# Sorting the rows of combined weight chunks with GpSimd copies, and a scatter in 64-row halves

## The chip, the cores and the metric

The kernel runs on one core of a Trainium2 chip. The core has five engines that run their own instruction streams and wait for each other by semaphores: TensorE (PE) multiplies, VectorE (DVE) and ScalarE (ACT) work elementwise and read TensorE's results out of PSUM, GpSimd (POOL) works elementwise on SBUF, and SyncE (SP) here only issues transfers (DMA). The metric is the device time of one execution in microseconds, lower is better.

## The reference

Four blocks update x, a float32 array of 256 rows (nodes) by 512, each on a layer norm of x and each added to x: a graph propagation of five steps, a mixture of 16 experts of which each row uses its top two, two relational graph layers, and a second, small mixture of experts. The two blocks that the change touches:

```python
# experts: for each expert e, with ce the weight of the row for it (0 for most)
hid = silu(x @ wg) * (x @ wu)          # 512 -> 1024
acc = acc + ce[:, None] * (hid @ wd)   # 1024 -> 512
...
# relational layer, twice; basis is 30 x 512 x 512, att 2 x 30
w = einsum('rb,bio->rio', att, basis)              # two 512 x 512 matrices
gate = sigmoid(x_j @ gate_w[r, :, 0]);  msgs[r] = gate[:, None] * x_j @ w[r]
agg = segment_sum(where(edge_type == 0, msgs[0], msgs[1]), row, 256)
h = agg + x @ root + bias
```

All of it is float32. The basis matrices of the two layers are 64 MB, the weights of the 16 experts 96 MB.

## The kernel before

**The weights w.** Each layer's basis is read in eight chunks of 64 input rows (4 MB each, `basis_chunk`). A chunk is combined by TensorE (`combine`): four groups of eight basis matrices times four residues j of the input row, 16 products with 32 stationary columns each; product j writes the PSUM rows 32j to 32j+31, first 16 rows of relation 0, then 16 of relation 1. The chunk stands in PSUM bank 3 or 4 as 128 rows by 512 outputs, but not in the order in which the later product wants its rows. So ScalarE copies it into `wstage` (`stage`), TensorE multiplies it by the 128 x 128 permutation `regroup` (`regroup`), and ScalarE copies the product into `wcomb` (`keep`). The bank is free for the next combination after `keep`, which counts `wcopied`. Twelve chunks (eight of layer 1, four of layer 2) go this way ahead of the experts. The other four, the late chunks, are loaded and combined after them (`combine_late`, `regroup_late`, `late_stage`, `late_keep`), since their place in `wcomb` holds other data until then.

**The edge loop.** While the chunks of layer 1 stream in, TensorE also adds up the edges into a 256 x 256 matrix in bank 0 (`edges`: six bf16 products for 128 edges, from one-hot rows that VectorE writes and ScalarE scales). One turn is one combination, one permutation product and eight such groups.

**The middle.** Then come the first block's matrix V, its transposes, five steps of four products, the second layer norm, the router and the choice of rows, with combinations 9 to 12 between them. SyncE issues the next transfers as the combinations free the `ring` slots (`combined`).

**The experts.** For each expert the gate, up and down matrices (2 MB each) are loaded into six slots of `ring`, two experts at a time; SyncE waits for `up_done` and `down_done` of the expert two before. TensorE computes gate and up with 64 stationary columns (64 rows of x, gathered), two products side by side for the two halves of 512 hidden columns; ScalarE and VectorE make `hid`; TensorE transposes it and multiplies by down. Each half of the partitions of bank 4 gets the sum over its own half of the hidden columns, for all 512 outputs. ScalarE copies it to `y`; `scatter` multiplies it by `ST`, whose rows 64 to 127 repeat the 64 slots, so that a product of 128 rows adds the two halves and puts them at their rows of x: one product of 512 columns for each of the two tiles, into banks 0 and 1. The scatter of an expert runs within the next one. VectorE adds bank 0 to tile 0 of x when the last tile-0 product is done (`tile_0_scattered`), bank 1 after the last one.

**The tail.** In each relational layer TensorE does root products, a late chunk, the sums over edges (`YT`, 64 products with 32 stationary columns, copied by ScalarE in four parts), and the adds of YT times `wcomb`, 16 products of 512 columns. `by_chunk` and `by_row` are the views of a row by which VectorE and ScalarE write the gated x (`gx`) in the order of the chunks. The bias loads are issued by GpSimd after the last edge count. GpSimd has nothing else to do but two memsets at the start.

## Time and profile before

| | us |
|---|---|
| median of 3 runs | 519.43 |
| lowest, highest | 515.61, 520.59 |
| the profiled execution, as timed | 519.25 |
| its span in the trace | 517.5 |

| engine | busy us | share of the span | instructions |
|---|---|---|---|
| TensorE | 479.0 | 93% | 2679 |
| VectorE | 192.6 | 37% | 644 |
| ScalarE | 140.4 | 27% | 281 |
| GpSimd | 2.8 | 1% | 8 |

The profile is one execution, recorded on the chip. The span runs from the first to the last instruction. A float32 product is recorded as two matrix instructions, so counts of rows are twice those of the code. A TensorE row that is booked busy can hold short waits, since the ends of its instructions are modelled; what an instruction waited for stands in brackets behind it. The granted clock (PEclk) is the share of 2.4 GHz that TensorE got. The mean is 0.987.

### The profile page before, as it was taken

To read this page: it belongs to the slowest core of one execution; us is meant where nothing else is said; L and a number is where in the kernel's file an instruction comes from. 1 tells how busy PE (TensorE), PEld (TensorE's weight loads), DVE (VectorE), ACT (ScalarE), POOL (GpSimd) and SP (SyncE) were. 2 spreads that over 40 slices of the span, in tenths; PEclk is the share of its full clock that TensorE was granted. 3 is DMA by queue.
4 is the path that set the end of the run, shared out by engine and by line. 5 is a ranking of instruction groups with operands and counts; after the bars stand their busy time and mean duration, and the time that the engine had idled before them with its cause. 6 is when DMAs were issued, how large, how long until landed. Compare 5 with 4: busy or idle time off the path is not lost.

```text
span 517.5 us, 7571 instructions
## 1 busy us (share of the span) xinstructions
PE 479.0 (93%) x2679; PEld 222.0 (43%) x2679; DVE 192.6 (37%) x644; ACT 140.4 (27%) x281; POOL 2.8 (1%) x8
## 2 busy tenths in 40 slices
PE   0898899999788999999999999999999789999987
PEld 0644555643432344444344443344443235435442
DVE  3783554443660242242423324242242350310362
ACT  2577787620023111110111111111111232023040
POOL 1000000000000000000000000000000000000000
PEclk9999999999889999999999999999999899999998
DMA  5989999999969999999999999999999999700001
GB/s 187 422 356 424 420 422 423 419 419 417 370 248 398 404 400 400 399 401 405 403 400 400 400 403 405 403 400 400 400 403 407 422 417 406 219 0 1 0 2 41
DMA packets 52885, 176.79 MB, mean 342 GB/s; under 512 B 7912, under 2 KB 9064, under 8 KB 44672
## 3 DMA queue, kind: packets, MB, share of 16 engines
q1 hardware_dynamic: 51952, 175.76, 86.3%
q0 software_dynamic: 160, 0.52, 0.3%
q10 hardware_dynamic: 752, 0.23, 0.2%
q8 instruction: 14, 0.23, 0.2%
q14 instruction: 7, 0.06, 0.0%
HBM read 175.97 MB, written 0.52 MB: 341 GB/s over the span
## 4 chain that ended last, share of the span: by engine, by line
PE 80%; DMA 8%; DVE 6%; SPq 3%; ACT 2%; issue 1%; DVEq 0%
PE bank L916 76%; DMA ring<-in_L_gnn_basis_dram 7%; SPq L360 1%; PE bank L1112 1%; DMA ew<-in_edge_weight_dram 1%; SPq L357 1%; PE bank L923 1%; DVE area L894 1%; ACT area L436 1%; SPq L301 1%; DVE h L604 1%; DVE stat L599 1%; PE bank L1058 1%; DVE atts L658 0%; DVE hT L611 0%
## 5 line engine op out<-in xcount | busy, mean ns | idle before, releaser
L916 PE MATMUL bank<-ring,area 128*64 128x512 f32 (+1 forms) x784 | 180.8, 598 | 4.8 <-issue 2.6
L916 PE MATMUL bank<-area 128*128 128x256 bf16 (+2 forms) x612 | 111.8, 331 | 10.5 <-ACT area L436 10.4
L916 PEld LDWEIGHTS bank<-ring,area 128*64 128x64 f32 (+1 forms) x784 | 59.5, 139 | 106.4 <-issue 104.8
L916 PEld LDWEIGHTS bank<-area 128*128 128x128 bf16 (+1 forms) x612 | 66.6, 114 | 64.7 <-issue 42.3
L916 PE MATMUL bank<-ring,attw 128*32 128x512 f32 x512 | 60.7, 616 | 8.0 <-DMA ring<-in_L_gnn_basis_dram 6.4
L436 ACT ACTIVATE area<-area,edge 128x256 bf16<-128x256 bf16 x128 | 52.0, 494 | 14.0 <-DVE area L640 14.0
L787 DVE TENSOR_TENSOR area<-area,bank 128x512 f32<-128x512 f32 x16 | 11.0, 688 | 82.7 <-PE bank L916 82.7
L758 DVE TENSOR_SCALAR area<-iota_b,edge 128x256 bf16<-128x256 bf16 x64 | 18.1, 283 | 62.3 <-PE bank L916 60.6
L916 PEld LDWEIGHTS bank<-ring,attw 128*32 128x32 f32 x512 | 15.7, 113 | 45.9 <-issue 36.6
L638 DVE TENSOR_SCALAR area<-iota_b,edge 128x256 bf16<-128x256 bf16 x64 | 18.2, 284 | 30.5 <-PE bank L916 30.4
L916 PE MATMUL bank<-wcomb,area 128*128 128x512 f32 x64 | 28.0, 592 | 0.0
L514 ACT COPY area<-bank 128x512 f32<-128x512 f32 x16 | 9.4, 586 | 60.7 <-PE bank L916 60.7
L506 ACT ACTIVATE area<-bank 128x512 f32<-128x512 f32 x16 | 9.6, 597 | 55.8 <-PE bank L916 55.8
L759 DVE TENSOR_SCALAR area<-iota_b,edge 128x256 bf16<-128x256 bf16 x64 | 21.8, 341 | 0.0
L640 DVE TENSOR_SCALAR area<-iota_b,edge 128x256 bf16<-128x256 bf16 x64 | 21.8, 341 | 0.0
L916 PE MATMUL bank<-wstage,const 128*128 128x512 f32 x32 | 18.5, 662 | 0.9 <-ACT wstage L442 0.9
L916 PEld LDWEIGHTS bank<-wcomb,area 128*128 128x128 f32 x64 | 12.1, 190 | 14.8 <-issue 14.3
L639 DVE TENSOR_SCALAR area<-iota_b,edge 128x256 bf16<-128x256 bf16 x64 | 17.9, 280 | 0.0
L916 PEld LDWEIGHTS bank<-area,h 128*128 128x128 f32 x128 | 15.5, 192 | 3.8 <-issue 3.6
L495 ACT COPY area<-bank 128x512 f32<-128x512 f32 x8 | 4.7, 587 | 45.7 <-PE bank L916 45.7
L916 PE MATMUL bank<-area,h 128*128 128x128 f32 x128 | 15.6, 275 | 0.0
L500 ACT COPY area<-bank 128x512 f32<-128x512 f32 x8 | 4.7, 586 | 39.7 <-PE bank L1058 39.7
(160 smaller groups left out, 314.6 us busy)
## 6 DMA issues: line engine op xcount, KB each, us to landing
ring<-in_L_gnn_basis_dram SPq DMA_DIRECT2D x64, 1024.0 KB, 13.6
ring<-in_L_ffn_gate_w_dram SPq DMA_DIRECT2D x16, 2048.0 KB, 15.1
ring<-in_L_ffn_up_w_dram SPq DMA_DIRECT2D x16, 2048.0 KB, 19.1
ring<-in_L_ffn_down_w_dram SPq DMA_DIRECT2D x16, 2048.0 KB, 17.5
root<-in_L_gnn_root_dram SPq DMA_DIRECT2D x2, 1024.0 KB, 20.0
wcomb<-in_L_gnn_gate_w_dram SPq DMA_DIRECT2D x2, 512.0 KB, 16.3
ring<-in_L_ffn_W_dram SPq DMA_DIRECT2D x1, 1024.0 KB
ring<-in_L_ffn_W_dram SPq DMA_DIRECT2D x4, 256.0 KB
```

The costliest lines, as they stand in the source:

```text
L301: sp.dma_start(ring[:, slots[g // 2], g % 2 * 4 * H:(g % 2 + 1) * 4 * H].rearrange("p (j o) -> p j o", j=4), rows[:, bass.ds(c * 4, 4), :] ...
L357: sp.dma_start(gate_w[:, l], g_d.rearrange("r n a -> r (n a)").unsqueeze(0) .broadcast_to([P, 2, H])).then_inc(ld_gates[l], 16)
L436: ins = act.mul(onehot[:, k, 2 + m], onehot[:, k, 1], edge[:, 4 + m, bass.ds(ch, 1)])
L506: act.activation(sg, bank[2][:], ACT.Silu).then_inc(silu_done, 1)
L514: act.copy(y[q], bank[4][:]).then_inc(y_copied, 1)
L638: dve.tensor_scalar(onehot[:, b, 1], iota_b[:], col[1], None, ALU.is_equal)
L639: dve.tensor_scalar(onehot[:, b, 0], iota_b[:], col[0], None, ALU.is_equal)
L640: dve.tensor_scalar(onehot[:, b, 2], iota_b[:], col[1], col[4], ALU.is_equal, ALU.mult).then_inc(onehot_ready, 1)
L758: dve.tensor_scalar(count_onehot[:, k, 0], iota_b[:], col[1], None, ALU.is_equal)
L759: dve.tensor_scalar(count_onehot[:, k, 1], iota_b[:], col[0], col[2], ALU.is_equal, ALU.mult).then_inc(count_ready, 1)
L787: dve.tensor_tensor(hid[q], sg, bank[3][:], ALU.mult).then_inc(hid_ready, 1)
L916: return pe.matmul(out, lhsT, rhs, start=start, stop=stop, skip_group_check=True)
```

## The change

The permutation product, its bank and its copy go. ScalarE still stages a chunk into `wstage`. GpSimd then makes five copies (`separate`): the whole 128 rows into `wcomb`, and after a wait for that one, four copies of 16 rows each from the neighbouring block of 32 over it. For that the combination writes the two relations in swapped order for odd j: `attw` holds a third block of 16 columns, a copy of the second relation's ahead of the first's, and `combine` takes two neighbouring blocks of it. Rows end up in another order than before, and `by_chunk` and `by_row` follow it; VectorE writes `gx` of relation 0 in two pieces a tile. A bank is now free after `stage`, and the two halves of `wstage` are free after GpSimd's copies.

The down product is split by output columns: each half of the partitions sums over all 1024 hidden columns, for 256 outputs. `y` is 256 wide, and the scatter is four products of 64 rows and 256 columns an expert. Banks 0 and 1 are one tensor `moe` that holds output halves; VectorE waits for all of the last scatter before it adds either tile. The constant `regroup` is no longer loaded.

```diff
-        attw = [sb(f"attw{l}", [P, BG, 2, 16]) for l in range(2)]
+        attw = [sb(f"attw{l}", [P, BG, 3, 16]) for l in range(2)]
...
-        y = [area[:, 4352 + 512 * q:4864 + 512 * q] for q in range(2)]
+        y = [area[:, 4352 + 512 * q:4608 + 512 * q] for q in range(2)]
...
         def by_chunk(row):
-            return row.rearrange("p (c i j) -> p i c j", c=WC, j=4)
+            return row.rearrange("p (m j i) -> p m j i", j=2, i=16)
 
         def by_row(row):
-            return row.rearrange("p (i c j) -> p i c j", c=WC, j=4)
+            return row.rearrange("p (i m j) -> p m j i", j=2, i=16)
...
+            def separate(c, q, done, n):
+
+                pool.tensor_copy(wcomb[:, c], wstage[:, q]).then_inc(wfilled, 1)
+                pool.wait_ge(wfilled, c + 1)
+                for w in range(4):
+                    other = 32 * (w ^ 1)
+                    ins = pool.tensor_copy(wcomb[32 * w:32 * w + 16, c], wstage[other:other + 16, q])
+                ins.then_inc(done, 1)
+                pool.wait_ge(done, n)
+
+            for n in range((WC + EARLY) // 2):
+                for q in range(2):
+                    pool.wait_ge(wstaged[q], n + 1)
+                    separate(2 * n + q, q, wcopied[q], n + 1)
+
+            def separate_late(n):
+                pool.wait_ge(late_staged, n + 1)
+                pool.wait_ge(glog_done, NT * (n // 2 + 1))
+                separate(WC + EARLY + n, n % 2, late_copied, n + 1)
+
+            separate_late(0)
             pool.wait_ge(counted, NE)
             for l, b_d in enumerate((bias1_d, bias2_d)):
                 pool.dma_start(bias[l][:], b_d.unsqueeze(0).broadcast_to([P, H])).then_inc(ld_bias, 16)
+            for n in range(1, NLATE):
+                separate_late(n)
...
                 act.wait_ge(combined[q], n + 1)
+                wait(act, wcopied[q], n)
                 act.copy(wstage[:, q], bank[3 + q][:]).then_inc(wstaged[q], 1)
-
-            def keep(q, n):
-                act.wait_ge(regrouped[q], n + 1)
-                act.copy(wcomb[:, bass.ds(n * 2 + q, 1), :].rearrange("p a n -> p (a n)"),
-                         bank[3 + q][:]).then_inc(wcopied[q], 1)
...
-                act.copy(y[q], bank[4][:]).then_inc(y_copied, 1)
+                act.copy(y[q], bank[4][:, 0:HALF]).then_inc(y_copied, 1)
...
             def late_stage(n):
                 act.wait_ge(late_combined, n + 1)
-                act.copy(wstage[:, 0], bank[4][:]).then_inc(late_staged, 1)
-
-            def late_keep(n):
-                act.wait_ge(late_regrouped, n + 1)
-                act.copy(wcomb[:, WC + EARLY + n], bank[4][:]).then_inc(late_copied, 1)
+                wait(act, late_copied, n - 1)
+                act.copy(wstage[:, n % 2], bank[4][:]).then_inc(late_staged, 1)
...
-                dve.tensor_tensor(attw[l][:], cst("diag16").unsqueeze(1).unsqueeze(1).broadcast_to([P, BG, 2, 16]),
-                                  atts[:, l].unsqueeze(3).broadcast_to([P, BG, 2, 16]), ALU.mult).then_inc(attw_ready, 1)
+                diag = cst("diag16").unsqueeze(1).unsqueeze(1)
+                link(dve.tensor_tensor(attw[l][:, :, 1:3], diag.broadcast_to([P, BG, 2, 16]),
+                                       atts[:, l].unsqueeze(3).broadcast_to([P, BG, 2, 16]), ALU.mult))
+                dve.tensor_copy(attw[l][:, :, 0], attw[l][:, :, 2]).then_inc(attw_ready, 1)
...
-                    dve.tensor_scalar(by_chunk(gx[:, 0, t]), by_row(h[:, t]), gates[:, 2 * t:2 * t + 1], None,
-                                      ALU.mult).then_inc(gx_ready, 1)
+                    for j in range(2):
+                        ins = dve.tensor_scalar(by_chunk(gx[:, 0, t])[:, :, j], by_row(h[:, t])[:, :, 1 - j],
+                                                gates[:, 2 * t:2 * t + 1], None, ALU.mult)
+                    ins.then_inc(gx_ready, 1)
...
-                        ins = mm(acc[32 * j:32 * j + 32, :], attw[l][:, g].rearrange("p r i -> p (r i)"),
+                        ins = mm(acc[32 * j:32 * j + 32, :], attw[l][:, g, j % 2:j % 2 + 2].rearrange("p r i -> p (r i)"),
...
                 pe.wait_ge(basis_loaded[q], (n + 1) * 16 * BASIS_DMAS)
-                wait(pe, wcopied[q], n)
+                wait(pe, wstaged[q], n)
                 combine(l, (2 * q, 2 * q + 1), bank[3 + q]).then_inc(combined[q], 1)
-
-            def regroup(q, n):
-
-                pe.wait_ge(wstaged[q], n + 1)
-                mm(bank[3 + q][:], cst("regroup"), wstage[:, q], True, True).then_inc(regrouped[q], 1)
...
-            def scatter_tile(t, e, q):
+            def scatter(e, q):
+
                 pe.wait_ge(y_copied, e + 1)
-                return mm(bank[t][:], ST[q][:, t * P:(t + 1) * P], y[q], False, False)
-
-            def scatter(e, q, last=False):
                 for t in range(NT):
-                    ins = scatter_tile(t, e, q)
-                    if last and t == 0:
-                        ins.then_inc(tile_0_scattered, 1)
+                    for f in range(2):
+                        half = slice(64 * f, 64 * f + 64)
+                        ins = mm(bank[f][:, t * HALF:(t + 1) * HALF], ST[q][half, t * P:(t + 1) * P], y[q][half], False, False)
                 ins.then_inc(scattered, 1)
...
-                for c in range(HC):
+                for k in range(2 * HC):
+                    at = k % HC * P + k // HC * 64
                     for f in range(2):
-                        ins = mm(bank[4][64 * f:64 * f + 64, :], hidT[q][:, c * P + 64 * f:c * P + 64 * f + 64],
-                                 ring[:, d, (f * HC + c) * H:(f * HC + c + 1) * H], c == 0, c == HC - 1)
+                        ins = mm(bank[4][64 * f:64 * f + 64, 0:HALF], hidT[q][:, at:at + 64],
+                                 ring[:, d, k * H + f * HALF:k * H + (f + 1) * HALF], k == 0, k == 2 * HC - 1)
...
             def combine_late(n):
                 pe.wait_ge(late_loaded[n], 16 * BASIS_DMAS)
-                wait(pe, late_copied, n)
+                wait(pe, late_staged, n)
                 combine(1, LATE[n], bank[4]).then_inc(late_combined, 1)
...
-                regroup_late(2 * l)
                 combine_late(2 * l + 1)
...
-                regroup_late(2 * l + 1)
-
...
+                for q in range(2):
+                    pe.wait_ge(wcopied[q], (WC + EARLY) // 2)
```

Three places in the order of instructions. The first is TensorE between the router and the first expert, before (`attw1` is the stationary of layer 2; a row is line, operation, output and inputs, columns, and in brackets the semaphores):

```order
L916 MATMUL bank7<-rwT,hT 128x16 x7
L916 MATMUL bank4<-wstage,const 128x512 [waits wstaged1]
L916 MATMUL bank3<-ring,attw1 32x512 [waits wcopied0,basis_loaded0]
L916 MATMUL bank3<-ring,attw1 32x512 x15
L916 MATMUL bank7<-small,const 128x16 [waits mask_ready]
L916 MATMUL bank7<-small,const 128x16 x2
```

And the same place with the change:

```order
L933 MATMUL bank7<-rwT,hT 128x16 x7
L933 MATMUL bank3<-ring,attw1 32x512 [waits wstaged0,basis_loaded0]
L933 MATMUL bank3<-ring,attw1 32x512 x15
L933 MATMUL bank7<-small,const 128x16 [waits mask_ready]
L933 MATMUL bank7<-small,const 128x16 x2
```

The permutation product is gone, and the combination waits for the stage copy of its bank instead of the copy into `wcomb`.

The second place is TensorE in the tail, from the last root products of a layer to the adds. Before:

```order
L916 MATMUL bank6<-root,hT 128x512 x3
L916 MATMUL bank4<-wstage,const 128x512 [waits late_staged]
L916 MATMUL bank4<-ring,attw1 32x512 [waits late_copied,late_loaded1]
L916 MATMUL bank4<-ring,attw1 32x512 x15
L916 MATMUL bank0<-CT,area 32x256 [waits counted,gx_ready]
```

With the change:

```order
L933 MATMUL bank6<-root,hT 128x512 x3
L933 MATMUL bank4<-ring,attw1 32x512 [waits late_staged,late_loaded1]
L933 MATMUL bank4<-ring,attw1 32x512 x15
L933 MATMUL moe<-CT,area 32x256 [waits counted,gx_ready]
L933 MATMUL moe<-CT,area 32x256 x31
```

Between root and combination nothing is left; the second permutation product of the layer, ahead of the adds, is gone in the same way. The third place is GpSimd's queue around the first late chunk, which before held only the two bias loads here:

```order
L408 COPY wcomb<-wstage 128x512 [waits glog_done,late_staged,wcopied1]
L412 COPY wcomb<-wstage 16x512 [waits wfilled]
L412 COPY wcomb<-wstage 16x512 x3
L429 DMA bias<-in_L_gnn_bias_dram 128x512 [waits counted,late_copied]
L429 DMA bias<-in_L_gnn_bias_dram 128x512
L408 COPY wcomb<-wstage 128x512 [waits glog_done,late_staged]
```

The bias loads now stand behind the copies of the first late chunk and ahead of those of the second.

## Rows read from the trace of the kernel before

**Rows 1.** The page: GB/s moved in 40 slices of 12.9 us.
```profile
GB/s 187 422 356 424 420 422 423 419 419 417 370 248 398 404 400 400 399 401 405 403 400 400 400 403 405 403 400 400 400 403 407 422 417 406 219 0 1 0 2 41
```

**Rows 2.** Stretches: span, PE, PEld, DVE, ACT, POOL busy; PEclk, DMA share, GB/s.
```profile
60.00:80.00 20.00, 19.99 (x166) 11.94 (x165) 10.65 (x48) 15.47 (x37) 0.00 (x0) 1.00 1.02 423
...
360.00:380.00 20.00, 19.66 (x100) 8.45 (x98) 6.80 (x18) 2.85 (x5) 0.00 (x0) 1.00 1.03 403
```

**Rows 3.** Timeline of the edge loop: start, us, engine, line, what, [idle before].
```profile
65.82 0.16 PEld L916 LDWEIGHTS bank<-ring,attw 128*32 128x32 f32 x8 [0.29 <-DMA ring<-in_L_gnn_basis_dram]
65.82 3.64 PE L916 MATMUL bank<-ring,attw 128*32 128x512 f32 x32
...
69.39 1.12 PE L916 MATMUL bank<-wstage,const 128*128 128x512 f32 x2
...
70.35 5.40 PE L916 MATMUL bank<-area 128*128 128x256 bf16 x48
...
75.73 0.16 PEld L916 LDWEIGHTS bank<-ring,attw 128*32 128x32 f32 x8 [0.26 <-DMA ring<-in_L_gnn_basis_dram]
```

**Rows 4.** Transfers issued in 160 to 175 us, then in 360 to 376: us to landing.
```profile
ring<-in_L_ffn_up_w_dram SPq DMA_DIRECT2D x1, 2048.0 KB, 16.7
...
ring<-in_L_ffn_up_w_dram SPq DMA_DIRECT2D x1, 2048.0 KB, 19.4
```

**Rows 5.** Timelines at the end of the experts: SP issue, PE.
```profile
368.56 2.70 SPq L326 DMA_DIRECT2D ring<-in_L_ffn_up_w_dram  x1
...
389.77 7.09 PE L916 MATMUL bank<-ring,area 128*64 128x512 f32 x32
...
408.53 5.03 PE L916 MATMUL bank<-ring,attw 128*32 128x512 f32 x32 [2.66 <-DMA ring<-in_L_gnn_basis_dram]
```

**Rows 6.** Timeline of the middle.
```profile
109.13 1.12 PE L916 MATMUL bank<-wstage,const 128*128 128x512 f32 x2
...
110.53 1.02 PE L916 MATMUL bank<-wstage,const 128*128 128x512 f32 x2
110.80 0.69 DVE L694 COPY area<-bank 128x512 f32<-128x512 f32 x1 [1.23 <-PE bank L1005]
111.54 3.70 PE L916 MATMUL bank<-h,area 128*128 128x512 f32 x8
...
140.97 2.05 PE L916 MATMUL bank<-wstage,const 128*128 128x512 f32 x2
...
142.96 4.70 PE L916 MATMUL bank<-ring,attw 128*32 128x512 f32 x32
...
147.73 0.38 SPq L330 DMA_DIRECT2D ring<-in_L_ffn_down_w_dram  x1
```

**Rows 7.** Stretch of 2 us in the middle; PEclk is third from the end.
```profile
144.00:146.00 2.00, 2.00 (x20) 0.45 (x14) 1.90 (x4) 1.46 (x3) 0.00 (x0) 0.71 0.51 213
```

**Rows 8.** Timeline of the tail.
```profile
422.24 1.02 PE L916 MATMUL bank<-wstage,const 128*128 128x512 f32 x2
...
422.68 1.29 DVE L777 TENSOR_TENSOR CT<-CT,bias 128x512 f32<-128x512 f32 x2
...
424.03 3.64 PE L916 MATMUL bank<-ring,attw 128*32 128x512 f32 x32 [0.77 <-ACT wcomb L545]
...
462.45 3.64 PE L916 MATMUL bank<-ring,attw 128*32 128x512 f32 x32 [0.77 <-ACT wcomb L545]
...
472.93 1.13 PE L916 MATMUL bank<-wstage,const 128*128 128x512 f32 x2
473.06 0.59 ACT L566 COPY area<-bank 128x512 f32<-128x512 f32 x1 [1.14 <-PE bank L916]
473.89 11.32 PE L916 MATMUL bank<-wcomb,area 128*128 128x512 f32 x26
```

**Rows 9.** Timeline of the start: GpSimd's larger memset, VectorE's product for attw.
```profile
1.21 0.96 POOL L402 MEMSET CT<- 128x1024 f32 x1
...
26.32 0.29 DVE L659 TENSOR_TENSOR attw<-const,atts 128x128 f32<-128x128 f32 x1
```

61 lines of the change are left out of this document (21 added, 40 removed).

## The prediction

> **What bounds the kernel now.** I read first the slices of the page [rows 1], then the table by stretches [rows 2], then the timelines at the four places where the change acts. The slices show a kernel in which almost everything looks full: the transfers run at 420 GB/s while the edges are worked on (slices 3 to 9), at 400 during the experts (slices 12 to 31), and end at slice 34. Between stands one hole, slice 11 with 248. In the last seven slices nothing is loaded and TensorE alone sets the pace. So I split the span into four parts and ask in each which wait ends last.
>
> *Edge loop, 40 to 105 us.* TensorE is booked 19.99 of 20 us, and the DMA share is 1.02 at 423 GB/s [rows 2]. The timeline tells who is ahead [rows 3]: the weight load of each combination stood idle for 0.29 or 0.26 us and was released by the basis transfer. The cadence is 75.73 - 65.82 = 9.91 us for 4 MB of basis, which is those 423 GB/s. The transfer is the bound, TensorE is 0.3 us short of it.
>
> *Middle, 105 to 160 us.* No stream covers it: the next transfers wait for combinations, these for the five propagation steps, the second layer norm and the router. The load of the first down matrix is issued at 147.73, as soon as the combination that began at 142.96 ends [rows 6]. The hole in the stream ends there.
>
> *Experts, 160 to 406 us.* TensorE is booked 19.66 of 20 and the DMA share is 1.03 at 403 GB/s [rows 2]. Which one is it? An up matrix landed 16.7 us after its issue early in the loop and 19.4 us after it at the end [rows 4]: the queue grows by 2.7 us over 13 experts, so the transfers are the slower side by 0.2 us an expert, and they never stop. TensorE only lives on what was loaded ahead. The up matrix of expert 15, issued at 368.56, landed at 388.0; TensorE took it at 393.3, the middle of the row at 389.77 [rows 5]. The reserve there is 5.3 us. And behind the experts TensorE stands 2.66 us until the next basis chunk has landed at 408.5 [rows 5]. That landing is the end of one unbroken stream that begins at 147.73.
>
> *Tail, 408.5 us to the end.* TensorE goes from one product to the next; the permutation products stand in that row [rows 8].
>
> **The change part by part.** *Permutation products.* 16 go. One takes 0.96 us of TensorE (69.39 to 70.35 [rows 3]).
>
> Seven of them stand in the edge loop, before 105 us. They fall into the wait for the basis: the wait grows from 0.3 to 1.25 us and the cadence stays 9.9. Worth 0. If the transfers could go faster, it would be 7 x 0.96 = 6.7 us.
>
> Ahead of the loop VectorE makes two more copies into attw, one a layer. The nearest row is the product that they follow, 0.29 us on twice the elements [rows 9]; a copy lies between 0.15 and 0.33 with its wait. I take 0.22, so 0.45 us for both. They stand ahead of the copy that releases the logits and so of the first combination, whose end releases the third chunk's transfer: the stream of the edge loop moves by +0.45.
>
> In the middle stand five. The one at 109.13 goes wholly: -0.96. The one at 110.53 lies under VectorE's copy of VT (110.80 to 111.49), and the first step starts at 111.54 right behind that copy [rows 6]: worth 0. So steps, norm and router come at +0.45 - 0.96 = -0.5. Then the one at 140.97 goes; it took 142.96 - 140.97 = 2.0 us, since the granted clock was at its lower level of 1.2 GHz there. The combination behind it begins 2.5 us earlier. It took 4.7 us where the same work takes 3.6 at 2.4 GHz [rows 3, 6], and the clock came back within 144 to 146 (0.71 in that stretch [rows 7]). From 4.63 us to the next product against 3.57 at full speed, 2.1 us were at half clock: it came back at 145.1. If it comes back as much earlier as the work ahead of it runs, 0.5 us, at 144.6, the combination runs 140.45 to 144.6 at half speed (2.07 us of work) and 1.5 us at full speed, to 146.1. That is 1.5 us earlier than 147.6. Bounds: 2.5 if the clock recovers with it, 0 if all of it runs at half clock (140.45 + 7.1). I take **-1.5 us** for the restart of the stream. The last two before expert 0 go as well, with a copy; expert 0 then starts about 1.5 + 2 x 0.96 + 0.5 (a copy of a bank, 0.59 in [rows 8], less what overlapped) = 3.9 us earlier, but the stream does not.
>
> *Experts.* The scatter changes from two products of 128 rows and 512 columns to four of 64 rows and 256 columns. In the best case two halves run side by side and it takes half, 0.9 us less an expert; if they don't pair it takes the same. The down product keeps its columns: 16 of 256 in pairs for 8 of 512. The copy of y is half as wide. TensorE then would want the last up matrix at 393.3 - 3.9 - 14 x 0.9 = 377, and it lands at 388.0 - 1.5 = 386.5. Without any gain in the scatter it would be 389.4 and the experts would end near 402, still ahead of the chunk that lands at 407.0. So the whole expert edit is worth **0**: its cover is the stream. Without that cover it would be 14 us.
>
> *Tail.* Where a permutation product and its copy stood between root and combination, the combination now follows at once: 424.03 - 422.24 = 1.79 us [rows 8], once in each layer: -3.58. The second product of the first layer goes with 0.96. In the second layer the one at 472.93 goes, but the adds need the last copy of YT, which ends at 473.06 + 0.59 = 473.65; they started at 473.89, so only 0.2 us comes out. Sum **-4.74 us**. The next chunk has landed by then: 4 MB at 420 GB/s after 407.0 is 417, it is wanted at 420.7.
>
> *GpSimd.* Five copies a chunk, sixteen chunks; no row shows one. The nearest is the memset of CT, 0.96 us for 1024 elements a partition [rows 9]. A copy of 512 lies between half of that and all of it, so a chunk costs T = 2.4 to 4.8 us; I take 4. In the edge loop T may be 9.9. The tightest place is the last chunk. Its combination, at 462.45 before [rows 8], begins 1.79 us earlier within this layer and ends at 464.3, its staging at 465; the adds start at 471.9 and read it after four products of 0.88, at 475.4, so T may be 10.4. Nothing of it is on the path. A gain it cannot bring: no work waits less for it. What queues behind it on GpSimd is the bias load, wanted only after the first layer's adds, some 14 us later.
> The Trainium skill (GPSIMD Engine Reference, Elementwise) gives 769 ns for 512 elements in the best loop; by an estimate from that page T is 3.8 us and the sum stays.
>
> *VectorE in the tail.* The gated rows are now written in two strided pieces a tile, and the copies of the first late chunk run beside the count work. The counts are done at 422.68 + 1.29 = 423.97 [rows 8], 1.9 us ahead of the end of the new combination (422.24 + 3.6); strides and turns cost between 0.3 us and three copies of 0.96, so 0 to 1.2 of it shows. I take **+0.4**.
>
> Sum: -1.5 - 4.74 + 0.4 = -5.8 us on the profiled execution's 519.25, whose span is 517.5 with 1.75 around it: 513.4, rounded to **513.5 us**. The median of before, 519.43, is 0.2 from that execution.
>
> **The rivals.**
> *The clock takes it back.* TensorE will stand still some 10 us ahead of the chunk at 407, not 2.66. Before, the combination behind that wait took 5.03 us instead of 3.6 [rows 5]. If all of it runs at 1.2 GHz it takes 7.1: +2.1; and in the middle the gain is then 0: +1.5. 513.5 + 3.6 = 517. For it speaks that the clock fell in both places already; against it, that it came back 3 us after work resumed at 408.5.
> *TensorE is the bound after all.* Then 16 x 0.96 and 14 us of scatter come out, 490 us. Against it stand the waits released by transfers in each chunk, the growing time to landing and a DMA share over 1.
> *Slower: GpSimd paces the chunks.* ScalarE's staging waits for the copies of two chunks before, the combination for the staging. VectorE's one-hots take 10.65 us in two cadences [rows 2], 5.3 in each; if the copies can't run beside it, T is 4.8 + 5.3 = 10.1, already over 9.9, and with copies of 1.3 us it is 12: eight chunks by 2.1 us are 17 us, 530 us. It decides from T = 9.9. Against it: turns between single instructions would hide both, since VectorE is free for the other 4.6 us of a chunk.
> The Trainium skill (SBUF — State Buffer, Who interferes with whom) states this as a rule: VectorE and GpSimd share a port pair, and one blocks the other for the whole instruction. No row of before has a GpSimd copy beside VectorE.
> *A little more.* The clock recovers with the work and the stream runs a little better: 508 to 511.
>
> **How the numbers follow.** The forecast, 511 to 516, gets 0.6; clock 0.2; a little more 0.06; TensorE-bound 0.04; GpSimd 0.08; the rest, 0.02, is no change. A measurement of this kernel tells about 1% from no change, here 514.2 and 524.6. Of the forecast 0.43 lies under 514.2; with the two larger gains faster is 0.53, slower 0.08, the same 0.39. The range 508.5 to 518 holds the forecast, most of the clock's case and part of the larger gain, 0.8.
>
> **What would show it.** Edge loop: cadence still 9.9 us, wait for the basis 1.2 us. Middle: down matrix issued near 146.2. Experts: TensorE now waits for gate or up matrices, busy under 19 of 20; the late chunk lands near 407. Tail: combination right behind root. GpSimd: copies of 0.5 to 1 us. It is wrong if the late chunk lands much before 406 (then the stream wasn't fixed), or if ScalarE's staging waits for GpSimd.

## The result

The changed kernel takes **516.12 us** (median of 20 runs, 514.03 to 517.95), the kernel before 519.26 us (20 runs, 515.61 to 521.68). The ratio is 0.9936, with a 95% interval from 0.9917 to 0.9955: faster by 3.1 us, which is less than 1%. The profiled execution of the changed kernel took 514.63 us (span 512.8, mean granted clock 0.976), that of before 519.25 us (span 517.5, clock 0.987).

The forecast was 513.5 us, in a range of 508.5 to 518.0. The time lies in the range, 2.6 us above the forecast, just outside the band of 511 to 516 that got 0.6 and near the 517 of the clock's rival. The change is worth less than 1%; the prediction had held a larger gain (0.53) for likelier than a change within 1% (0.39).

### The profile page after: what moved, and what is told of

It is laid out like the page before. It is cut to its first block, busy times and chain, and to the rows that moved or that the text cites. A ratio compares the mean times of both kernels' runs of the same rounds, so it can differ in the third digit from the quotient of the medians.

```text
span 512.8 us, 8243 instructions
## 1 busy us (share of the span) xinstructions
PE 458.9 (89%) x2967; PEld 236.8 (46%) x2967; DVE 209.5 (41%) x650; ACT 130.7 (25%) x265; POOL 53.9 (11%) x88
## 4 chain that ended last, share of the span: by engine, by line
PE 51%; DMA 26%; SPq 12%; DVE 7%; ACT 2%; issue 2%; DVEq 0%
PE bank L933 45%; DMA ring<-in_L_gnn_basis_dram 14%; DMA ring<-in_L_ffn_up_w_dram 11%; SPq L324 6%; PE moe L933 3%; SPq L362 1%; SPq L303 1%; SPq L359 1%; DMA ew<-in_edge_weight_dram 1%; PE bank L940 1%; DVE area L911 1%; ACT area L461 1%; PE bank L1115 1%; SPq L328 1%; DVE h L617 1%
## 5 line engine op out<-in xcount | busy, mean ns | idle before, releaser
L933 PE MATMUL bank<-ring,area 128*64 128x256 f32 (+2 forms) x1040 | 181.1, 491 | 9.2 <-DMA ring<-in_L_ffn_up_w_dram 4.3
L933 PEld LDWEIGHTS bank<-ring,area 128*64 128x64 f32 (+1 forms) x1040 | 80.3, 137 | 97.1 <-issue 76.5
L933 PE MATMUL moe<-area 128*128 128x256 bf16 (+2 forms) x520 | 68.4, 316 | 9.7 <-ACT area L461 9.7
L933 PEld LDWEIGHTS moe<-area 128*128 128x128 bf16 (+2 forms) x520 | 50.4, 123 | 37.2 <-issue 20.0
L408 POOL COPY wcomb<-wstage 128x512 f32<-128x512 f32 x16 | 9.9, 617 | 405.3 <-ACT wstage L560 279.2
L412 POOL COPY wcomb<-wstage 16x512 f32<-16x512 f32 x64 | 41.2, 644 | 3.0
L773 DVE TENSOR_SCALAR area<-iota_b,edge 128x256 bf16<-128x256 bf16 x64 | 18.1, 283 | 53.0 <-PE bank L933 51.5
L933 PE MATMUL bank<-area 128*128 128x256 bf16 (+2 forms) x156 | 32.2, 329 | 0.6 <-DVE area L677 0.6
L651 DVE TENSOR_SCALAR area<-iota_b,edge 128x256 bf16<-128x256 bf16 x64 | 19.5, 305 | 20.4 <-PE moe L933 20.3
L653 DVE TENSOR_SCALAR area<-iota_b,edge 128x256 bf16<-128x256 bf16 x64 | 26.6, 416 | 0.0
L933 PEld LDWEIGHTS bank<-area 128*128 128x128 bf16 (+1 forms) x156 | 16.1, 114 | 16.0 <-issue 10.0
L652 DVE TENSOR_SCALAR area<-iota_b,edge 128x256 bf16<-128x256 bf16 x64 | 22.4, 350 | 0.0
L774 DVE TENSOR_SCALAR area<-iota_b,edge 128x256 bf16<-128x256 bf16 x64 | 21.9, 342 | 0.2 <-issue 0.2
L529 ACT COPY area<-bank 128x256 f32<-128x256 f32 x16 | 6.0, 373 | 61.0 <-PE bank L933 61.0
```

The costliest lines, as they stand in the source:

```text
L408: pool.tensor_copy(wcomb[:, c], wstage[:, q]).then_inc(wfilled, 1)
L412: ins = pool.tensor_copy(wcomb[32 * w:32 * w + 16, c], wstage[other:other + 16, q])
L651: dve.tensor_scalar(onehot[:, b, 1], iota_b[:], col[1], None, ALU.is_equal)
L652: dve.tensor_scalar(onehot[:, b, 0], iota_b[:], col[0], None, ALU.is_equal)
L653: dve.tensor_scalar(onehot[:, b, 2], iota_b[:], col[1], col[4], ALU.is_equal, ALU.mult).then_inc(onehot_ready, 1)
L773: dve.tensor_scalar(count_onehot[:, k, 0], iota_b[:], col[1], None, ALU.is_equal)
```

## The profile after the change

The slices of the page, of the changed kernel; the row of before is in [rows 1].

```profile
GB/s 180 422 359 425 422 420 422 422 417 415 396 282 345 407 398 400 400 404 404 401 400 400 402 405 403 399 400 402 403 403 399 420 423 415 292 36 1 1 0 41
```

The hole is still there. Slice 11 rose from 248 to 282, and slice 12 fell from 398 to 345. The table by stretches (columns as in [rows 2]):

```profile
60.00:80.00 20.00, 18.12 (x163) 11.25 (x162) 13.89 (x48) 14.69 (x35) 6.63 (x10) 1.00 1.01 421
360.00:380.00 20.00, 19.54 (x133) 10.89 (x129) 8.46 (x23) 3.12 (x6) 0.00 (x0) 1.00 1.03 402
```

In the edge loop TensorE went from 19.99 to 18.12 us of 20, and the transfers still move 421 GB/s. That is what the forecast said: the permutation products fell into the wait. Among the experts TensorE is still booked 19.54 of 20 us, where "under 19" was forecast. The timeline there, of the weight loads (PEld) and the products (PE), to be held against [rows 3]:

```profile
65.74 0.16 PEld L933 LDWEIGHTS bank<-ring,attw 128*32 128x32 f32 x8 [1.23 <-DMA ring<-in_L_gnn_basis_dram]
65.74 3.64 PE L933 MATMUL bank<-ring,attw 128*32 128x512 f32 x32 [0.95 <-DMA ring<-in_L_gnn_basis_dram]
...
75.66 3.64 PE L933 MATMUL bank<-ring,attw 128*32 128x512 f32 x32 [0.93 <-DMA ring<-in_L_gnn_basis_dram]
```

The cadence is 75.66 - 65.74 = 9.92 us, 9.91 before. The wait of the weight load, the row that the forecast had read, grew from 0.29 to 1.23 us (forecast 1.25); the products themselves now wait 0.95 us, where their row before shows no wait.

Now the middle, by the timelines of TensorE, of SyncE's queue, of GpSimd and of VectorE, in order of time. Rows of before: [rows 6].

```profile
110.56 3.70 PE L933 MATMUL bank<-h,area 128*128 128x512 f32 x8 [0.85 <-DVE area L709]
...
140.45 5.26 PE L933 MATMUL bank<-ring,attw 128*32 128x512 f32 x32
145.78 0.38 SPq L332 DMA_DIRECT2D ring<-in_L_ffn_down_w_dram  x1
146.50 0.62 POOL L408 COPY wcomb<-wstage 128x512 f32<-128x512 f32 x1 [7.98 <-ACT wstage L468]
147.18 2.59 POOL L412 COPY wcomb<-wstage 16x512 f32<-16x512 f32 x4
147.19 0.63 DVE L748 TENSOR_SCALAR small<-small 128x32 f32<-128x32 f32 x1
147.85 0.62 DVE L749 TENSOR_TENSOR small<-small 128x32 f32<-128x32 f32 x1
...
148.75 0.19 PE L933 MATMUL bank<-const,small 128*1 128x1 f32 x2 [2.27 <-DVE small L750]
...
150.19 3.45 PE L933 MATMUL bank<-area,h 128*128 128x128 f32 x16 [0.40 <-DVE area L760]
...
157.47 0.37 SPq L328 DMA_DIRECT2D ring<-in_L_ffn_up_w_dram  x1
```

The down matrix is issued at 145.78, 1.95 us earlier than the 147.73 of [rows 6], and even earlier than the 146.2 that was forecast. But look further down. GpSimd copies chunk 10, and VectorE's operations beside it take 0.63 and 0.62 us. The trace of before has these two at 0.18 and 0.19; here the first of them, and the next up matrix:

```profile
148.99 0.18 DVE L733 TENSOR_SCALAR small<-small 128x32 f32<-128x32 f32 x1
...
156.98 0.37 SPq L326 DMA_DIRECT2D ring<-in_L_ffn_up_w_dram  x1
```

TensorE waits 2.27 us for VectorE, 1.24 before, and its next products (150.19, the first gather) take 3.45 us, 1.95 before: the granted clock was 0.65 and 0.50 in the stretches of 2 us from 150 to 154, and 1.00 there before. When the combination of chunk 11 is done, the next up matrix is issued at 157.47. Before it was at 156.98. So between two issues in the same queue, 1.95 us of gain turned into 0.5 us of loss. By the starts of the rows, the waits for VectorE on this way grew by 1.6 us and the products at the lower clock by 1.7, and 0.86 us of a permutation product went. That makes 2.4 us more, the 1.95 gained and the 0.5 lost. With the down matrix a gate matrix was issued, so 4 MB of transfer lie between the two issues, an estimate of 10 us at the rates of the trace (10.4 at 403 GB/s, 9.9 at 423). Before, 156.98 - 147.73 = 9.25 us: the queue had not run dry. Now 157.47 - 145.78 = 11.69 us: it had. Stretches of 2 us show a hole behind each of the two; the stretch from 158 to 160 moved 410 GB/s before:

```profile
144.00:146.00 2.00, 2.00 (x20) 0.60 (x12) 1.83 (x6) 0.22 (x1) 0.00 (x0) 1.00 0.10 41
...
158.00:160.00 2.00, 1.31 (x7) 0.57 (x9) 0.00 (x0) 1.83 (x3) 1.71 (x3) 1.00 0.69 211
160.00:162.00 2.00, 2.00 (x12) 0.86 (x10) 0.00 (x0) 0.00 (x0) 1.34 (x3) 1.00 0.87 334
```

The end of the experts, by the timeline of TensorE; rows of before: [rows 5].

```profile
388.60 3.65 PE L933 MATMUL bank<-ring,area 128*64 128x512 f32 x16 [1.37 <-DMA ring<-in_L_ffn_up_w_dram]
...
398.77 1.14 PE L933 MATMUL moe<-area 64*128 64x256 f32 x8
409.06 5.77 PE L933 MATMUL bank<-ring,attw 128*32 128x512 f32 x32 [9.15 <-DMA ring<-in_L_gnn_basis_dram]
414.77 0.66 PE L940 MATMUL bank<-const,h 128*128 128x128 f32 x4
```

TensorE is now ahead of the stream: it waits for the last up matrix, and 9.15 us for the late chunk instead of 2.66. The chunk itself comes 0.53 us later, at 409.06 instead of 408.53, and its combination takes 5.77 us instead of 5.03. Its granted clock:

```profile
402.00:404.00 2.00, 0.00 (x0) 0.00 (x0) 0.56 (x2) 1.36 (x2) 0.00 (x0) 0.79 1.01 414
...
412.00:414.00 2.00, 2.00 (x16) 0.48 (x12) 0.00 (x0) 0.00 (x0) 0.00 (x0) 0.65 1.01 422
```

It fell to 0.50 (1.2 GHz) while TensorE stood idle, and was back at 1.00 (2.4 GHz) some 4 us after work had begun.

The tail, TensorE, and VectorE's end of the counts; rows of before: [rows 8].

```profile
423.60 3.64 PE L933 MATMUL bank<-ring,attw 128*32 128x512 f32 x32
425.60 1.29 DVE L792 TENSOR_TENSOR CT<-CT,bias 128x512 f32<-128x512 f32 x2
427.06 3.64 PE L933 MATMUL moe<-CT,area 128*32 128x256 f32 x64
434.09 14.00 PE L933 MATMUL bank<-wcomb,area 128*128 128x512 f32 x32
...
459.48 3.64 PE L933 MATMUL bank<-ring,attw 128*32 128x512 f32 x32
...
470.83 4.53 PE L933 MATMUL bank<-wcomb,area 128*128 128x512 f32 x10 [0.80 <-ACT area L580]
```

From the first transpose of the tail (414.77, before 413.50) to the adds of the second layer (470.83, before 473.89) it takes 56.06 us, before 60.39: 4.33 us gained. So at the adds of the second layer the changed kernel is ahead by 473.89 - 470.83 = 3.06 us. The two profiled spans differ by 4.7. The other 1.6 us are the clock in the last 12 us, which fell in the profiled execution of before (0.50 in its stretch from 504 to 506 us) and not in that of the changed kernel. It isn't the change's: other kernels that contain the change show the same fall (0.50 from 500 to 502 in the last kernel of "Which issue sets the stream"). The medians differ by 3.1 us, near the 3.06. But that the two agree so closely is in part chance: the profiled execution of before, with that fall in it, took its kernel's median, and the one of the changed kernel took 1.5 us less than its own.

## The experiments

Each was timed beside the kernel before. A profiled execution begins its first combination between 27.8 and 29.8 us, whatever the kernel, since the loads of the start vary. So where traces are compared below, times are counted from that first combination (28.33 in before, 28.08 in the changed kernel). The late chunk then lands at 380.20 before and at 380.98 in the changed kernel.

### The expert edit undone, and alone

The first kernel is the changed one with the parts of the diff undone that concern `y`, the down product, `scatter` and `add_experts`. The second is the kernel before with these parts alone.

> The changed kernel with the expert edit undone: the scatter again as two products of 128 rows and 512 columns, the down product split by the two halves of FF, y 512 wide. Stream theory (experts wait for an unbroken stream of matrices, so the 0.75 us an expert that the scatter saves is hidden): the late chunk still lands at 409, give or take 0.5, TensorE waits some 12 us less among the experts, and the time stays within 0.5 us of the changed kernel's 516.1. Rival (TensorE is part of the bound, since it now stands at the up matrices only part of the time): each expert costs 0.3 to 0.75 us more, and the time rises by 5 to 12 us. A shorter wait ahead of the late chunk may give back up to 0.7 us in its combination (5.77 us now, 5.03 before).

Measured: 516.12 us, ratio 0.9943 [0.9912, 0.9974]; the changed kernel has 516.12 and 0.9936. TensorE, without the expert edit:

```profile
402.48 2.74 PE L934 MATMUL moe<-area 128*128 128x512 f32 x6
408.74 6.43 PE L934 MATMUL bank<-ring,attw 128*32 128x512 f32 x32 [3.52 <-DMA ring<-in_L_gnn_basis_dram]
```

The last products of the experts end at 405.2 instead of 399.9, the late chunk lands at 408.74. 5.3 us of TensorE's work went into the wait, 9.15 to 3.52 us; the combination behind it took 6.43 instead of 5.77 us. The sizes were over-expected: 12 us of saved scatter (16 by 0.75) left only 5.3 us at the end. TensorE, once ahead of the stream, waits at the up matrices: four waits, 4.3 us together, in the changed kernel, and none without the expert edit.

> The kernel before with the expert edit alone: scatter in 64-row halves, down split by output columns, y 256 wide. Stream theory: nothing in the middle moves, so the late chunk lands 408.5 us into the span as before, give or take 0.5 for the start; TensorE's wait ahead of it grows from 2.66 to 6 to 10 us; the time is that of the kernel before, 519 to 520.5. The clock's part of it: the combination behind the longer wait takes 5.7 us instead of 5.03, so the time rises by up to 0.7. Rival (the expert edit is worth something by itself): the late chunk lands earlier and the time falls by 2 us or more.

Measured: 520.55 us, ratio 1.0029 [1.0003, 1.0055]. The late chunk's row:

```profile
407.60 5.78 PE L918 MATMUL bank<-ring,attw 128*32 128x512 f32 x32 [10.12 <-DMA ring<-in_L_gnn_basis_dram]
```

It landed 379.8 us after the first combination, 0.4 us earlier than before, and the wait went from 2.66 to 10.12 us. The combination took 5.78 instead of 5.03 us, and the tail's products stand 0.3 us later. The edit alone costs about 1 us by the medians rather than nothing; its interval barely leaves out a ratio of 1. Both runs agree that the expert edit brings nothing where its cover is.

### Which issue sets the stream

> The changed kernel, in which GpSimd separates the chunk with number 10 only once the first gather is done, so that none of its copies runs beside VectorE's chain that turns positions into choices. Theory (the copies lengthen VectorE's operations): the three operations after the positions take 0.18 to 0.2 us each again instead of 0.63, 0.62 and 0.19; the wait of 2.27 us on TensorE shrinks to about 1.3, the next up matrix is issued near 156.4 instead of 157.5, the late chunk lands about 1 us earlier, and the time falls by 0.5 to 1.2 us. Rival (the operations are slow for another reason, or the fall of the clock there sets the issue): the operations stay at 0.6 us or the issue stays within 0.3 us of 157.5, and the time does not move.

```
     for q in range(2):
         pool.wait_ge(wstaged[q], n + 1)
+        if n == WC // 2 + 1 and q == 0:
+            pool.wait_ge(gathered, 1)
```

Measured: 513.54 us, ratio 0.9894 [0.9843, 0.9945]. VectorE, in this kernel:

```profile
149.75 0.18 DVE L750 TENSOR_SCALAR small<-small 128x32 f32<-128x32 f32 x1
149.96 0.19 DVE L751 TENSOR_TENSOR small<-small 128x32 f32<-128x32 f32 x1
```

The operations are back at 0.18 us, so GpSimd's copies were what lengthened them. The wait on TensorE went from 2.27 to 1.24 us, its value before the change, the up matrix is issued 128.55 us after the first combination instead of 129.39, and the late chunk lands 1.44 us earlier. That is although the down matrix was issued 1 us later than in the changed kernel (118.66 against 117.70): in the changed kernel the up matrix's issue was the one that counted. Here it comes 9.89 us behind the down matrix's, the stretches from 154 to 170 show no hole, and the down matrix's sets the stream again. The clock fell here as well (0.65 and 0.50 from 150 to 154, the gather took 3.06 us), so that fall is not the work of these copies; its cause stays open. The median fell by 2.6 us, more than expected; the intervals of the two ratios overlap, so the size is the trace's 1.4.

> The changed kernel with TensorE's second combination of the middle (chunk 11) moved ahead of the first gather, right behind the products of positions, where TensorE waits for VectorE's choices. Stream theory (what the experts wait for is the stream, and its second hole at 158 to 164 us, some 2 us of transfer, comes from the late issue of the up matrix at 157.5): the issue comes at about 150, the hole is gone, the stretches from 150 to 164 run at 400 GB/s, the late chunk lands at about 407 instead of 409, and the time is 514 (1.5 to 2.5 us less). Expert 0 starts 1 to 3 us earlier, which is worth nothing. Rival (the late landing has another cause, for example the pace in the expert loop): the hole goes and the late chunk still lands within 0.5 us of 409, time unchanged.

```
     ... mask[:, 0], False, True).then_inc(pos_done, 1)
+    combine_early(1, 1, WC // 2 + 1)
...
     gather(0)
-    combine_early(1, 1, WC // 2 + 1)
```

Measured: 512.69 us, ratio 0.9881 [0.9828, 0.9933]. The timeline of this kernel, SyncE's queue and TensorE:

```profile
146.39 0.38 SPq L332 DMA_DIRECT2D ring<-in_L_ffn_down_w_dram  x1
150.72 0.37 SPq L328 DMA_DIRECT2D ring<-in_L_ffn_up_w_dram  x1
...
407.01 6.04 PE L933 MATMUL bank<-ring,attw 128*32 128x512 f32 x32 [9.21 <-DMA ring<-in_L_gnn_basis_dram]
```

and its stretch at the place of the second hole:

```profile
158.00:160.00 2.00, 2.00 (x12) 0.76 (x10) 0.00 (x0) 0.60 (x1) 0.00 (x0) 1.00 1.03 410
```

The late chunk lands at 407.01, as expected, 2.7 us earlier from the first combination. One line moved and no work saved; the time of the forecast is reached. The missing 2 us of the prediction are the second hole.

The traces so far, and two of kernels with the same order in the middle, show it as a rule. Times from the first combination, in us:

| kernel | down issued | up issued | between | late chunk | chunk less down | chunk less up |
|---|---|---|---|---|---|---|
| chunk 11 behind the positions | 117.65 | 121.98 | 4.33 | 378.27 | 260.6 | 256.3 |
| before | 119.40 | 128.65 | 9.25 | 380.20 | 260.8 | 251.6 |
| copies of chunk 10 held back | 118.66 | 128.55 | 9.89 | 379.54 | 260.9 | 251.0 |
| before, with the expert edit alone | 117.75 | 128.63 | 10.88 | 379.78 | 262.0 | 251.2 |
| changed | 117.70 | 129.39 | 11.69 | 380.98 | 263.3 | 251.6 |
| changed, without the expert edit | 117.65 | 129.97 | 12.32 | 380.58 | 262.9 | 250.6 |

Where less than 10 us lie between the issues, the chunk lands 260.6 to 260.9 us after the down matrix's. Where more lie between them, that distance grows, and the chunk keeps 250.6 to 251.6 us from the up matrix's instead. The kernel with two passes (below) has 12.32 us between them and 250.5. The fourth row is the plainest: there the down matrix was issued 1.65 us earlier than before without any edit to the middle (the combination ahead of it began 1.0 us earlier and took 4.04 us instead of 4.70), the up matrix as before, and the chunk landed only 0.4 us earlier.

> The changed kernel with both combinations of the middle moved: chunk 10 into the gap of 2.1 us between the two transposes of the second layer norm, chunk 11 behind the router. Stream theory: the down matrix is issued at about 137 instead of 145.8, while chunk 11 is still on its way until 142.6, so neither hole is left; the stream is continuous from 132.6 on and comes 4 to 5.5 us earlier; the late chunk lands near 404 and the time is about 511 (4 to 6 us less than the changed kernel). The router comes 1.6 us later, which costs nothing as long as TensorE waits at the up matrices. Rival (the experts' pace is TensorE's): the time moves with the start of expert 0, that is by less than 1 us in either direction.

```
     combine_early(1, 1, WC // 2)
-    transpose_h(2)
+    transpose_h(2, range(1))
+    combine_early(1, 0, WC // 2 + 1)
+    transpose_h(2, range(1, 2))
... (behind the router)
-    combine_early(1, 0, WC // 2 + 1)
+    combine_early(1, 1, WC // 2 + 1)
... (behind the first gather)
-    combine_early(1, 1, WC // 2 + 1)
```

Measured: 514.94 us, ratio 0.9911 [0.9880, 0.9942]: 1.2 us gained, not 4 to 6. The expectation was wrong in two places. TensorE in this kernel:

```profile
136.17 3.64 PE L933 MATMUL bank<-ring,attw 128*32 128x512 f32 x32 [2.17 <-DMA ring<-in_L_gnn_basis_dram]
...
146.12 6.28 PE L933 MATMUL bank<-ring,attw 128*32 128x512 f32 x32 [2.98 <-DMA ring<-in_L_gnn_basis_dram]
...
161.42 8.91 PE L933 MATMUL bank<-ring,area 128*64 128x512 f32 x32 [0.77 <-ACT area L510]
```

and a stretch of it:

```profile
166.00:168.00 2.00, 2.00 (x12) 0.63 (x9) 0.00 (x0) 0.60 (x1) 0.00 (x0) 1.00 0.28 99
```

Chunk 10 lands at 136.2 and chunk 11 at 146.1, not at 142.6, because the matrices of expert 0 go ahead of them in the queue. And with both holes closed a third opened at 166 us, with nothing moved at all from 168 to 170. The next gate matrix goes into the place of expert 0's. Expert 0 started at 161.42 instead of 158.69, since the combination ahead of it waited 2.98 us for its chunk and ran at the lower clock (6.28 us), and its own first products took 8.91 us instead of 7.09. The ring holds 12 MB, by an estimate 30 us of stream at 405 GB/s; whoever is late in freeing a part of it makes the hole.

> The changed kernel with chunk 10's combination in the gap between the two transposes of the second layer norm, chunk 11's behind the products of positions, and GpSimd's copies of chunk 10 held back until the first gather is done. From the runs so far the late chunk lands 260.8 us after the stream resumes, where that is the later of the down issue and the up issue less 10 us (4 MB of transfer stand between them), and, in the run with both combinations early, a third hole came behind, since the next gate matrix waits for expert 0. Theory: down is issued at about 140, up at about 153.5, the next gate at about 165 before the queue runs dry at 166, so no hole is left after chunk 11 has landed at 146; the late chunk lands at about 405, and the time is 510 to 512. Rival (expert 0 comes late again, so the third hole stays): late chunk at 408 to 409, time 513.5 to 515.

The diff is the one above, but with the second combination behind the positions, as in the kernel with one combination moved, and with GpSimd's wait.

Measured: 512.03 us, ratio 0.9861 [0.9837, 0.9886]. The late chunk landed at 407.68, 378.9 us from the first combination: 2.1 us earlier than in the changed kernel, though not at 405. Down was issued at 139.85, up at 155.74, the next gate at 166.72. The stream was not unbroken: the stretch from 156 to 158 moved 147 GB/s, and those from 162 to 166 moved 324 and 337. Again the combination ran at the lower clock (6.16 us; 5.00 us of idle time stand ahead of the products before it). So neither kernel got past what moving one combination gives. Mean rate in the 50 us that begin 100 us after the first combination, and the landing:

| kernel | GB/s | late chunk, from the first combination | median |
|---|---|---|---|
| before | 354 | 380.20 | 519.26 |
| changed | 355 | 380.98 | 516.12 |
| copies of chunk 10 held back | 360 | 379.54 | 513.54 |
| chunk 11 behind the positions | 370 | 378.27 | 512.69 |
| both combinations early | 349 | 380.31 | 514.94 |
| the same, behind the positions, copies held back | 371 | 378.92 | 512.03 |

1 GB/s less in 50 us at 405 GB/s is 0.12 us of transfer. From the changed kernel the rates say -0.6, -1.9, +0.7 and -2.0 us, the landings -1.4, -2.7, -0.7 and -2.1. The two agree within 1.4 us and not better. The kernel before with the expert edit alone, whose middle is the same program as before's, has 359 GB/s, so 5 GB/s is a spread between executions. The first two rows are what matters: over the whole middle the change made the stream no faster at all.

### GpSimd's pace

Each of the eight chunks of the edge loop is separated m times, in passes that each wait for the one before: `for r in range(m)` around the five copies.

> The changed kernel in which GpSimd separates each of the eight chunks of the edge loop four times over (the same copies into the same rows). This is the prediction's case that GpSimd paces the chunks, made true on purpose. From 3.3 us a chunk in the trace of the changed kernel T becomes about 13. Theory (threshold at T = 9.9, since ScalarE's staging waits for the copies of two chunks before): the cadence of two chunks at two buffers is set by T alone, each of some seven chunks takes 3.3 us more, the time rises by 20 to 26 us. Rival (the two staging buffers and VectorE's slack hide it): less than 5 us. If instead VectorE's one-hots, slowed while GpSimd copies, become the bound, the cadence exceeds T.

Measured with four passes: 530.70 us, ratio 1.0201 [1.0164, 1.0238], 14.6 us more than the changed kernel. ScalarE's stagings in this kernel:

```profile
80.93 0.59 ACT L477 COPY wstage<-bank 128x512 f32<-128x512 f32 x1 [5.99 <-POOL wcomb L417]
94.97 0.59 ACT L477 COPY wstage<-bank 128x512 f32<-128x512 f32 x1 [7.08 <-POOL wcomb L417]
```

The mechanism is as expected: the staging waits for GpSimd, and the cadence is 94.97 - 80.93 = 14.0 us, four times 3.5. The count was wrong. The first chunks go into the two staging buffers, and only three steps of the cadence are longer than 9.9 (combinations at 76.52, 89.46, 103.53 and 117.28): 10.9 us there, the rest in the middle.

> The changed kernel in which GpSimd separates each of the eight chunks of the edge loop twice. With four passes T was 3.45 us a pass, 13.9 us a chunk, and the cadence became 13.9. With two passes T is 6.9, below the 9.9 of the basis transfer. Threshold theory: the cadence stays 9.9 and the time stays within 1 us of the changed kernel's 516.1. Rival (each pass costs, through the turns in which VectorE waits for GpSimd): a third of the 14.6 us that four passes cost, 4 to 5 us more.

Measured with two passes: 515.74 us, ratio 0.9934 [0.9901, 0.9966]. The same as the changed kernel. Its stretch of the edge loop:

```profile
60.00:80.00 20.00, 18.11 (x164) 11.08 (x160) 19.00 (x54) 15.65 (x37) 13.09 (x20) 1.00 1.01 420
```

Two combinations there begin at 66.67 and 76.62, so the cadence is 9.95 us, and the second still waits 0.96 us for its chunk. A threshold is there, and the rival "each pass costs" is out. Between T = 6.9 and T = 13.8 a chunk the cost goes from nothing to 14.6 us; no run places it closer to 9.9. Yet VectorE is booked 19.00 of 20 us in this kernel, 13.89 in the changed one and 10.65 in [rows 2], for the same operations. By these rows it would be the next bound; no run shows it as one.

### The wait ahead of the late chunk put to use

> The changed kernel with the tail's start in another order: the transposes of the third layer norm and the root products of the first layer stand ahead of the late chunk's combination, in the 9 us in which TensorE waits for that chunk, and the products of counts and gated rows stand between the first and the second late combination. Theory (the wait of 9 us is time that the tail can use, since only the combination needs the chunk): the combination starts at about 412.5 behind the root products, the adds at about 427 instead of 434.1, and the time falls by 6 to 8 us, to 508 to 510. Rival one (the following chunks then come too late): the second late combination waits for its chunk, which lands at about 419, and the gain is 3 to 4.5 us. Rival two (the clock): root products behind the idle time run at 1.2 GHz, 7 us longer, and the gain falls to 1 to 3 us.

```
     for l in range(2):
         if l == 0:
-            combine_late(0)
             transpose_h(3, range(1))
         ... (root products of the layer)
-        combine_late(2 * l + 1)
+        combine_late(0 if l == 0 else 3)
         ... (products of counts and gated rows)
+        if l == 0:
+            combine_late(1)
```

ScalarE's stagings stand in the matching order. Measured: 511.81 us, ratio 0.9867 [0.9836, 0.9899], with runs from 508.24 (the profiled one) to 515.34. TensorE, in this kernel:

```profile
386.88 3.65 PE L934 MATMUL bank<-ring,area 128*64 128x512 f32 x16 [1.34 <-DMA ring<-in_L_ffn_up_w_dram]
...
404.28 3.78 PE L934 MATMUL bank<-root,hT 128*128 128x512 f32 x4 [0.67 <-ACT hT L454]
...
424.17 3.62 PE L934 MATMUL bank<-ring,attw 128*32 128x512 f32 x32
427.71 14.00 PE L934 MATMUL bank<-wcomb,area 128*128 128x512 f32 x32
```

No product of the tail waits for a chunk any more; the adds start at 427.71 instead of 434.09, 6.8 us earlier from the first combination. The medians differ by 4.3 us only. The profiled execution was the fastest of six, and its rows say why: in it the stream itself came earlier. TensorE took the last up matrix 358.3 us after the first combination (386.88), 360.5 in the changed kernel (388.60). Without these 2.2 us the tail's order is worth 4.7 us in the trace, near what the medians say.

> The two reorderings together: the middle of the run with the unbroken stream and the tail with the root products first. Theory (the experts' end follows the stream, the tail follows the experts' end once the late chunk's landing is covered): both gains add, 4.1 us from the middle and 4.3 us (6.3 in the profiled execution) from the tail, 506 to 509. Rival (they share a cover: with root first the late chunk's landing is hidden, so a stream that comes earlier is worth nothing more): 510 to 512, the tail's gain alone. The experts' last up matrix is itself waited for, so the rival holds only as far as TensorE's own work sets their end.

Measured: 509.96 us, ratio 0.9810 [0.9772, 0.9848]. That is 1 us above the 506 to 509 of the theory and at the lower end of the rival's 510 to 512, so the times alone don't decide between them; the traces behind the next run do.

> The changed kernel with only chunk 11's combination moved behind the positions, GpSimd's copies of chunk 10 held back, and the tail with the root products first. The down matrix's issue binds the stream (about 146 us), not the up matrix's or the next gate's. Theory: the late chunk's stream comes 2 us earlier than in the changed kernel, as with the combination alone (512.7), and the tail gives 4.3 us (6.3 in the profiled execution): 506.5 to 509. Against the kernel with the unbroken stream it tells whether the combination inside the layer norm is worth anything: within 1 us if, as worked out, chunk 11's landing at 146 is the floor for both.

Measured: 508.39 us, ratio 0.9785 [0.9740, 0.9829]. **This is the lowest median of the study**, 2.1% under the kernel before; three combinations stand at another place in it and GpSimd has a wait more; no work is saved against the changed kernel. Against the one with the combination inside the layer norm the intervals overlap, so that extra move is worth nothing that can be measured. By the medians the middle's move adds 1.9 us to the tail's in the one and 3.4 us in the other. In the profiled executions the adds of the first layer start 399.2 us from the first combination with the tail's edit alone, and 400.1 and 399.6 with both, which looks like nothing. But TensorE took the last up matrix at 358.3 with the tail's edit alone, as said above, and at 359.6 and 358.6 with both. The row of the last kernel:

```profile
388.27 3.65 PE L936 MATMUL bank<-ring,area 128*64 128x512 f32 x16 [1.38 <-DMA ring<-in_L_ffn_up_w_dram]
```

From that matrix to the adds it takes 40.8, 40.5 and 40.9 us. So with the tail in this order its start follows the stream, and the gain of the middle isn't covered; how large it is there stays open between the 1.9 and 3.4 us of the medians. One combination of the middle took 6.35 and 6.06 us in the two kernels with both, 4.98 in the one with the tail's edit alone, which is part of why that execution was as early without the move.

> The kernel with both reorderings, and the expert edit undone. The prediction costed the expert edit at nothing because the wait ahead of the late chunk covers it; with the root products first that cover is gone. In the changed kernel without the expert edit the last scatter ended at 405.2 instead of 399.9. Theory (an edit worth nothing under a cover is worth its full price without it): the experts end about 5 us later, of which about 1 us comes back since the third layer norm of tile 0 then starts before tile 1 is scattered: 3.5 to 6 us slower than with the edit. Rival (something else covers it still): within 1 us of the kernel with both reorderings.

Measured: 516.92 us, ratio 0.9949 [0.9918, 0.9980]: 7.0 us slower than the same kernel with the expert edit. TensorE, without it:

```profile
404.45 2.74 PE L937 MATMUL moe<-area 128*128 128x512 f32 x6
410.63 0.66 PE L944 MATMUL bank<-const,h 128*128 128x128 f32 x4 [3.43 <-DVE h L621]
```

and with it:

```profile
399.46 1.13 PE L936 MATMUL moe<-area 64*128 64x256 f32 x8
404.89 1.12 PE L943 MATMUL bank<-const,h 128*128 128x128 f32 x4 [4.30 <-DVE h L620]
```

The experts' last product ends at 407.2 instead of 400.6, and the tail's first transpose starts 5.7 us later. The same edit that was worth 0.0 us beside the wait is worth some 6 us when other work uses the wait.

## Why the prediction was right or wrong

| step | forecast | shown |
|---|---|---|
| edge loop, seven products | 0, wait grows to 1.25 | 0; cadence 9.92, wait 1.23 |
| two copies for attw | +0.45 | 0.20 us each; lost in the spread of the start (2.0 us) |
| middle, first step | -0.5 | -0.98, with the start 0.25 us earlier |
| down matrix issued | 146.2 | 145.78 |
| up matrix issued behind it | not asked | 157.47, before 156.98 |
| late chunk | -1.5 (407.0) | +0.53 (409.06) |
| combination behind the wait | 0 | +0.74 |
| expert edit | 0 | 0 (and 6 without cover) |
| tail, permutation products | -4.74 | -4.33 with VectorE's part |
| VectorE in the tail | +0.4 | 0, by 0.17 us |
| sum | -5.8 | -3.1 |

**The step that failed** is "the restart of the stream": *that landing is the end of one unbroken stream that begins at 147.73*. In the trace of before this was true, with little to spare: the next issue in the queue came 9.25 us behind, and 4 MB take 9.9 to 10.4. The forecast moved the first issue by 1.5 us and did not ask whether the second moves with it. With the first 1.95 us earlier, the second had to come about 1 us earlier; it came 0.5 us later. Six traces bear this out (the table above). The combination of chunk 11 comes after VectorE's choices and the first gather, and on this way two things were added: VectorE's operations beside GpSimd's copies (0.63 for 0.18 us; without them the landing comes 1.4 us earlier) and a lower clock (the gather took 3.45 us, before 1.95; it takes 2.05 in the kernel with the combination ahead of it). Why the clock fell there is not shown. With the combination moved out of this way, the late chunk landed at 407.01, forecast 407.0; counted from the first combination that is 1.9 us earlier than before, forecast 1.5.

**The time came as near as it did with some luck.** Of the 5.84 us of the sum 3.06 are there at the adds. The stream missed by 2.0 us, the combination behind the wait by 0.7 and the tail's products by 0.4, and the 0.4 set aside for VectorE gave the last of these back. The profiled execution, on which the sum was made, came out at 514.63, only 1.2 us off, since 1.6 us of clock fell in the other one's last stretch.

**The clock** was forecast to cost nothing in the likeliest case and 2.1 us in its rival. It cost 0.74 at the late chunk, and 1.7 us in the middle, on the way to the up matrix, where the rival had not placed it. The rival's 517 is near the measured time, but its two conditions did not come: the late combination took 5.77 us, not 7.1, and the down matrix was issued earlier. That a longer wait makes it worse is not shown: the combination behind the late chunk took 5.03 us after a wait of 2.66, but 6.43 after 3.52, 5.08 after 9.90 (in the kernel with both combinations early and the copies held back) and 5.6 to 6.5 after 9.2 to 10.1 in the others. It lies between 5 and 6.5 us whatever the wait.

**The tail** came out as worked out. From transpose to combination it takes 8.83 us instead of 10.53 (-1.70, forecast -1.79), from there to the adds 10.49 for 11.44 (-0.95, forecast -0.96); in the second layer -1.70 and -0.09 (forecast -1.79 and -0.2). VectorE's part was over-costed. The gated rows do take longer (2.54 us for 4 operations on half a row each, 0.88 before for 2 on whole rows; GpSimd's copies run beside them until 423.12, so strides and copies are not told apart). The counts end at 426.89, 2.9 us later than before, of which 1.27 are the later start of the whole tail. TensorE wants them at 427.06. So some 1.65 us came of the 0.3 to 2.9 that were forecast, and none of it showed.

**GpSimd** takes 0.62 us for a copy of 128 rows and 0.64 for one of 16, so T, its time for a chunk, is 3.2 to 3.5 us, under the 4 that were taken. The rival "GpSimd paces the chunks" has the right mechanism, and its threshold of 9.9 lies between the 6.9 and 13.8 us of the two kernels with more passes; it had its chance in VectorE's turns, and these take less than was feared: an operation waits for one of GpSimd's, not for all five.

**TensorE-bound** is ruled out twice, by the cadence of the edge loop and by the kernel without the expert edit. The sign "busy under 19 of 20" among the experts failed (19.54): TensorE's waits at the up matrices add up to 4.3 us over all experts.
